# The front of a transformer tower's first attention: order of constants, anchor shifts, banks of the maxima

## The diff under test

The pooling stage computes both differences, then the anchor columns, then combines block 0, takes its moments, and combines block 1. GpSimd runs the pooling's constants ahead of the weight splits. The anchor vectors (each head's 32 features, times lam) are computed on every partition from broadcast inputs and folded into the query weights as six more columns of the value weights, so the values' product (now by every eighth token) gives the shifts as well; the products of line 1102 go. The turned scores read their keys by every eighth token to match. Head 0's natural products rotate over three pairs of banks. Tiles are laid differently: differences, gates and turned differences lie in tiles of later use, and the exponentials share the place of the input pairs.

```diff
 def pool_stage(...):
+    expo = sb("expo", [P, 4 * SEQ])
+    pairs = expo[:, 0:TILES * 2 * D].rearrange("p (t i d) -> p t i d", t=TILES, i=2)
+    diff, gate = (t[:, :, :].rearrange("p (g t) d -> p g t d", g=2) for t in (k.acc, k.xn))
+    diffT = k.xnT[:, :, :].rearrange("p g (j c) -> p g j c", j=KC)
...
-        difference(0)
+        for g in range(NBLK):
+            difference(g)
+        stage.idle_vector(dve)
+        combine(0)
+        stage.first_block(dve)
         for g in range(1, NBLK):
-            difference(g)
-            combine(g - 1)
-        combine(NBLK - 1)
+            combine(g)
 def attention0_stage(...):
+    DA = D + HEADS0
+    first_banks = banks(k, 2, 2), psN, banks(k, 0, 2)
...  sync
+        sp.dma_start(aw[:, :], anchor_w.rearrange("d h e -> (d h e)").partition_broadcast(P)).then_inc(s["anchor_in"], 16)
+        sp.dma_start(an[:, :], anchors.rearrange("h e -> (h e)").partition_broadcast(P)).then_inc(s["anchor_in"], 16)
+        sp.dma_start(lm[:, :], lam.partition_broadcast(P)).then_inc(s["anchor_in"], 16)
         sp.dma_start(wv[:, :, :], wv_dram).then_inc(s["v_in"], 16)
         wait(sp, s["setup"], 1)
-        for h in range(HEADS0):
-            (three transfers of aw, an, lm for each head)
...  tensor, make_values
+            wait(pe, s["anchor_made"], 1)
-                cols = slice((2 * n + u) * P, (2 * n + u + 1) * P)
+                cols = slice(2 * n + u, TOK, TPS)
-                    done = pe.matmul(k.psum[:, (6 + n) % 8, u * D:(u + 1) * D], x[:, cols], w[:, chunk, :], ...)
+                    done = pe.matmul(k.psum[:, (6 + n) % 8, u * DA:(u + 1) * DA], x[:, cols], w[:, chunk, :], ...)
-        def shifts(t):
...
+        def first_natural(t):
             if t == 0:
+                wait(pe, s["placed0"], 96)
+            if t == 1:
                 wait(pe, s["qk_low_ready"], 6)
+            if t == 2:
+                wait(pe, s["v_low"], TILES // 2)
+                wait(pe, s["shift_copied"], TILES // 2)
+            for blk in range(2):
+                wait(pe, s["top_ready"], 2 * (t - 3) + blk + 1)
+                pe.matmul(first_banks[t % 3][:, blk, :], q3[0:Q3, 0, slice(t, SEQ, TPS)], k3[0:Q3, 0, blk * BLOCK:(blk + 1) * BLOCK],
+                          start=True, stop=True).then_inc(s["nat_ready"], 1)
...  scores
-                done = pe.matmul(psX[...], k3[:, slot, kt * P:(kt + 1) * P], q3[...], ...)
+                done = pe.matmul(psX[...], k3[:, slot, slice(kt, SEQ, TPS)], q3[...], ...)
...
         for t in range(TPS):
-            natural(0, t, -STEPS)
-            shifts(t)
+            first_natural(t)
...  vector
+    def anchor_columns(dve):
+        own = Own(dve, s["anchor_own"])
+        wait(dve, s["anchor_in"], 3 * 16)
+        rows = aw[:, :].rearrange("p (d c) -> p d c", c=HEADS0 * 6)
+        own.step(dve.tensor_tensor(rows, rows, an[:, :].unsqueeze(1).to_broadcast([P, HD0, HEADS0 * 6]), ALU.mult))
+        own.step(dve.tensor_reduce(anchor[:, :, :], aw[:, :].rearrange("p (d h e) -> p h d e", h=HEADS0, e=6), AXX, ALU.add))
+        own.step(dve.tensor_tensor(anchor[:, :, :], anchor[:, :, :], wide(lm[:, :], HD0), ALU.mult))
+        wait(dve, s["wqk_in"], 8 * 16)
+        for j in range(2):
+            for first, heads, at in ((0, 4, 0), (4, 2, 8 * HD0)):
+                last = dve.tensor_tensor(anchored[:, j, first:first + heads, :],
+                                         wqk[:, j, at:at + heads * HD0].rearrange("p (h d) -> p h d", d=HD0), anchor[:, first:first + heads, :], ALU.mult)
+        own.step(last)
+        own.step(dve.tensor_reduce(wa[:, :, :], anchored[:, :, :, :], AXX, ALU.add))
+        own.step(dve.tensor_copy(wv_high[:, :, D:DA], wa[:, :, :]))
+        dve.tensor_tensor(wv_low[:, :, D:DA], wa[:, :, :], wv_high[:, :, D:DA].bitcast(F32), ALU.subtract).then_inc(s["anchor_made"], 1)
...  values_low
+            dve.tensor_copy(shift[:, :, tiles].rearrange("p h t -> p t h"), both[:, :, D:DA]).then_inc(s["shift_copied"], 1)
...  audio_tower
-                run(nc, [attention.early, pool, norm, attention, f0_weights.first_loads()])
+                pool.idle_vector, pool.first_block = attention.anchor_columns, lambda dve: norm.moments_of(dve, 0)
+                run(nc, [attention.setup, pool, attention.split, norm, attention, f0_weights.first_loads()])
```

More of the change, by code:

```diff
@@ L184, in pool_stage @@
     sb, sem = part.sbuf, part.semaphore
-    pairs = sb("pairs", [P, TILES, 2, D])
+    qk_high, qk_low = sb("qk_high", [P, 3 * SEQ], F32R), sb("qk_low", [P, 3 * SEQ], F32R)
     w = sb("w", [KP, KC, D])
-    spare = sb("spare", [P, 3 * SEQ])
-    diff, gate = (spare[:, n * 2 * TPB * D:(n + 1) * 2 * TPB * D].rearrange("p (g t d) -> p g t d", g=2, d=D) for n in range(2))
-    diffT = sb("diffT", [KP, 2, KC, BLOCK])
+    expo = sb("expo", [P, 4 * SEQ])
+    pairs = expo[:, 0:TILES * 2 * D].rearrange("p (t i d) -> p t i d", t=TILES, i=2)
+    diff, gate = (t[:, :, :].rearrange("p (g t) d -> p g t d", g=2) for t in (k.acc, k.xn))
+    diffT = k.xnT[:, :, :].rearrange("p g (j c) -> p g j c", j=KC)
     scaled = sb("scaled", [P, 2, TPB, D])
@@ L293, in pool_stage @@
     stage.done = tuple((h_ready, g + 1) for g in range(NBLK))
-    stage.spare = pairs[:, :, :, :].rearrange("p a b c -> p (a b c)"), spare[:, :]
+    stage.qk, stage.expo = (qk_high[:, :], qk_low[:, :]), expo[:, :].rearrange("p (n c) -> p n c", c=SEQ)
     return stage
@@ L590, in norm_stage @@
     stage.logits_read = (router_own, 1 if R.hidden else 2 + (R.logit_bias is not None)) if R else None
-    stage.choose, stage.early = choose, early
+    stage.choose, stage.early, stage.moments_of = choose, early, moments_of
     stage.ready = lambda signals: ready.extend(signals)
@@ L1003, in attention0_stage @@
     sb, sem = part.sbuf, part.semaphore
-    wv, wv_high, wv_low = sb("wv", [P, 2, D]), sb("wv_high", [P, 2, D], F32R), sb("wv_low", [P, 2, D], F32R)
+    DA = D + HEADS0
+    wv, wv_high, wv_low = sb("wv", [P, 2, D]), sb("wv_high", [P, 2, DA], F32R), sb("wv_low", [P, 2, DA], F32R)
     wqk = sb("wqk", [P, 2, 12 * HD0])
@@ L1007, in attention0_stage @@
     wo = sb("wo", [VR, HEADS0, D + 1])
-    aw, an, lm = sb("aw", [P, 2, 6]), sb("an", [P, 2, 6]), sb("lm", [P, 2])
-    anchor, anchor_block = sb("anchor", [P, 2]), sb("anchor_block", [P, 2, HEADS0])
-    qk_high, qk_low = (t.bitcast(F32R).rearrange("p (c n) -> p c n", c=3) for t in pool.spare)
+    an, lm, wa = sb("an", [P, HEADS0 * 6]), sb("lm", [P, HEADS0]), sb("wa", [P, 2, HEADS0])
+    qk_high, qk_low = (t.rearrange("p (c n) -> p c n", c=3) for t in pool.qk)
     q3, k3 = sb("q3", [Q3 + 1, QK_SLOTS, SEQ], F32R), sb("k3", [Q3 + 1, QK_SLOTS, SEQ], F32R)
@@ L1015, in attention0_stage @@
     column = sb("column", [P, 2, TPS], F32R)
-    expo = sb("expo", [P, SLOTS, SEQ])
+    expo = pool.expo
+    aw, anchor, anchored = sb("aw", [P, HD0 * HEADS0 * 6]), sb("anchor", [P, HEADS0, HD0]), sb("anchored", [P, 2, HEADS0, HD0])
     expo_high, expo_low = sb("expo_high", [P, SLOTS, SEQ], F32R), sb("expo_low", [P, SLOTS, SEQ], F32R)
@@ L1020, in attention0_stage @@
     psX, psN, psO = banks(k, 0, 4), banks(k, 4, 2), banks(k, 6, 2)
-    names = ("setup v_in v_split v_ready v_high v_low anchor_in own pool_own pool_turn wqk_in wqk_split wo_in proj_ready qk_high_ready qk_low_ready "
-             "placed0 placed1 placed2 anchor_made shift_ready shift_copied nat_ready top_ready top_made column_own column_ready row_in "
+    first_banks = banks(k, 2, 2), psN, banks(k, 0, 2)
+    names = ("setup v_in v_split v_ready v_high v_low anchor_in anchor_own anchor_made own pool_own pool_turn wqk_in wqk_split wo_in proj_ready qk_high_ready qk_low_ready "
+             "placed0 placed1 placed2 shift_copied nat_ready top_ready top_made column_own column_ready row_in "
              "scores_ready exp_ready high_ready low_ready weighed out_copied w_ready w_added low_by_dve setup_own").split()
@@ L1087, in make_values @@
             for u in range(2):
-                cols = slice((2 * n + u) * P, (2 * n + u + 1) * P)
+                cols = slice(2 * n + u, TOK, TPS)
                 passes = ((k.x_high, wv_high, 0), (k.x_low, wv_high, 0), (k.x_high, wv_low, 0), (k.x_tail, wv_high, 1), (k.x_tail, wv_low, 1))
                 for nth, (x, w, chunk) in enumerate(passes):
-                    done = pe.matmul(k.psum[:, (6 + n) % 8, u * D:(u + 1) * D], x[:, cols], w[:, chunk, :], start=(nth == 0), stop=(nth == 4))
+                    done = pe.matmul(k.psum[:, (6 + n) % 8, u * DA:(u + 1) * DA], x[:, cols], w[:, chunk, :], start=(nth == 0), stop=(nth == 4))
             done.then_inc(s["v_ready"], 1)
-        def shifts(t):
+        def first_natural(t):
             if t == 0:
+                wait(pe, s["placed0"], 96)
+            if t == 1:
                 wait(pe, s["qk_low_ready"], 6)
[L1098 to L1103, removed]
+            if t == 2:
[5 more added lines that the diff above has]
```

(35 more changed lines are left out.)

## The program it belongs to

```python
window = x[:, pairs of tokens]                       # (b, n, 2, 192)
weights = softmax(einsum('bnpc,cd->bnpd', window, w), axis=2)
h = sum(weights * window, axis=2)                    # pooling, 2048 -> 1024 tokens
x = layernorm(h)
q, k, v = (x @ W.T).reshape(b, t, 6, 32).transpose(0, 2, 1, 3)   # for Wq, Wk, Wv
scores = einsum('bhqd,bhkd->bhqk', q, k) * 32 ** -0.5
anchor_h = einsum('hde,he->hd', anchor_w, anchors)
scores = scores + (lam[None, :, None] * einsum('bhtd,hd->bht', q, anchor_h))[..., None]
h = h + (softmax(scores) @ v) @ Wo.T                 # heads put side by side
```

## The kernel as it stood

| what | before |
|---|---|
| median of 2 runs | 1097.57 us (1097.34 to 1097.8) |
| profiled execution | 1097.46 us |
| its span on the slowest core | 1095.6 us (cores 1087.6 to 1095.6) |
| TensorE busy, share of the span | 881.4 us, 80% |
| VectorE | 736.7 us, 67% |
| ScalarE | 484.9 us, 44% |
| GpSimd | 366.9 us, 33% |
| mean granted TensorE clock, slowest core | 0.854 of full |
| granted clock from 0 to 30 us, 60 to 80 us | 1.00, 0.50 |
| line 1115 (natural products), 0 to 90 us | 31 matmuls, 704 ns each |
| line 1102 (anchor products), 0 to 90 us | 64 matmuls, 285 to 390 ns each |

### One profiled run, no edit

One profiled execution on the slowest core, in us unless ns is written; L12 is line 12 of the kernel. 1 busy time (PEld: TensorE's weight loads), 2 busy tenths in 40 slices (PEclk: granted clock), 3 DMA queues, 4 the chain that ended last, 5 costly groups with the idle time before them and its releaser, 6 DMA issues. The chain is left out here.

```text
span 1095.6 us, 13086 instructions; the slowest of 8 cores (1087.6 to 1095.6 us)
## 1 busy us (share of the span) xinstructions
PE 881.4 (80%) x4304; PEld 694.4 (63%) x4304; DVE 736.7 (67%) x1719; ACT 484.9 (44%) x715; POOL 366.9 (33%) x498
## 2 busy tenths in 40 slices
PE   2699888859899999697999699948993777763896
PEld 2586555537788888646788648747882523432886
DVE  2757765566666666515666582587998589886796
ACT  1407665845233333111333320614542378893773
POOL 1007644748344540122330050043431112244220
PEclk9857987989899999899999899868997756565898
DMA  4121110202121100410100310021101000001340
GB/s 96 40 47 29 29 30 0 80 0 80 40 69 45 47 1 1 126 40 1 40 1 1 96 24 1 1 63 34 44 8 63 38 1 1 1 1 28 133 153 29
DMA packets 24227, 42.78 MB, mean 39 GB/s; under 512 B 11264, under 2 KB 15744, under 8 KB 24160
## 3 DMA queue, kind: packets, MB, share of 16 engines
q1 hardware_dynamic: 24160, 41.95, 13.4%
HBM read 37.00 MB, written 0.20 MB: 34 GB/s over the span
## 5 line engine op out<-in xcount | busy, mean ns | idle before, releaser
L835 PE MATMUL psum<-f_wb_split,f_hid_high 128*128 128x384 f32 x440 | 133.4, 368 | 10.7 <-DVE xn L935 8.5
L863 ACT ACTIVATE f_hid_high<-f_hid 128x512 fp32r<-128x512 f32 (+1 forms) x158 | 89.6, 567 | 73.8 <-DVE f_hid L889 70.0
L902 DVE TENSOR_TENSOR f_hid_low<-f_hid,f_hid_high 128x512 fp32r<-128x512 f32 (+1 forms) x158 | 103.1, 661 | 18.3 <-ACT f_hid_high L863 15.4
L889 DVE TENSOR_TENSOR f_hid<-f_silu,psum 128x512 f32<-128x512 f32 x78 | 53.6, 687 | 89.9 <-ACT f_silu L855 89.9
L837 PE MATMUL psum<-f_wb_split,f_hid_low 128*128 128x192 f32 x440 | 111.9, 254 | 0.0
L1353 POOL TENSOR_TENSOR a_expo_low<-a_expo,a_expo_high 128x1024 fp32r<-128x1024 f32 x36 | 92.9, 2598 | 49.9 <-ACT a_expo_high L1216 49.7
L835 PEld LDWEIGHTS psum<-f_wb_split,f_hid_high 128*128 128x128 f32 x440 | 84.7, 193 | 16.5 <-issue 13.7
L855 ACT ACTIVATE f_silu<-psum 128x512 f32<-128x512 f32 x78 | 46.7, 599 | 104.8 <-PE psum L317 104.8
L837 PEld LDWEIGHTS psum<-f_wb_split,f_hid_low 128*128 128x128 f32 x440 | 86.0, 195 | 1.4
L317 PE MATMUL psum<-x_high,f_wa_high 128*128 128x512 f32 x188 | 77.1, 410 | 10.0 <-DVE f_hid L889 7.8
L1283 DVE TENSOR_REDUCE a_tops<-psum 128x1 f32<-128x512 f32 x96 | 62.0, 685 | 33.3 <-PE psum L1115 32.9
(11 more groups left out here) (376 smaller groups left out, 2247.8 us busy)
## 6 DMA issues: line engine op xcount, KB each, us to landing
f_w_wa<-in_f_in SPq DMA_DIRECT2D x21, 768.0 KB, 5.2
f_w_wb<-in_f_out SPq DMA_DIRECT2D x8, 576.0 KB, 5.6
f_w_wb<-in_f_out SPq DMA_DIRECT2D x13, 288.0 KB, 2.8
f_w_wa<-in_f_in SPq DMA_DIRECT2D x8, 256.0 KB, 2.7
po_pairs<-in_x SPq DMA_DIRECT2D x2, 768.0 KB, 8.7
a_q<-po_pairs SPq DMA_DIRECT2D x12, 128.0 KB, 2.4
a_k<-po_pairs SPq DMA_DIRECT2D x12, 128.0 KB, 2.4
f_w_wb<-in_f_out SPq DMA_DIRECT2D x8, 192.0 KB, 2.4
```

The source lines that it names most:

```text
L835: pe.matmul(psD[:, s % OUT_SLOTS * tpb + t, 0:2 * D], hid_high[:, s % 2, f, cols], wb_split[:, e2, f].rearrange("p a b -> p (a b)"), start ...
L863: act.activation(hid_high[:, s % 2, f, :], hid[:, n % HID_SLOTS, :], ACT.Copy).then_inc(high_ready, 1)
L889: dve.tensor_tensor(hid[:, n % HID_SLOTS, :], silu[:, n % 2, :], psA[:, 2 * (n % 2) + 1, 0:block], ALU.mult).then_inc(chunk_ready, 1)
L902: dve.tensor_tensor(hid_low[:, s % 2, f, :], hid[:, slot, :], hid_high[:, s % 2, f, :].bitcast(F32), ALU.subtract).then_inc(hidden, 1)
```

## Expected

The prediction took chains of waits, not a busy engine, to bound the kernel where the change acts. Gains of 6.2 + 0.5 + 11.8 = 18.5 us took 1097.6 to 1079 us, with 1074 to 1086 in 8 of 10 cases.

## On the chip

Change in run time: -0.82%.

| | before | with the change |
|---|---|---|
| median of all runs | 1098.27 us (17 runs) | 1087.76 us (18 runs) |
| ratio to before | | 0.9918 (0.9886 to 0.995) |
| profiled execution | 1097.46 us | 1096.49 us |
| its span on the slowest core | 1095.6 us | 1094.4 us |
| median span of the eight cores | 1091.4 us | 1080.1 us |

By the ratio the change brings 9.0 us (0.82% of 1098.27; 5.5 to 12.5 us by its interval); 18.5 us were forecast. In some executions the cores of one die are granted a lower clock; cores 4 and 5 of the profile after are such, so its slowest core says little, and two of the experiments have no usable ratio.

A forecast was written before the change was run, and what follows sets the result against it.

The forecast's parts named there:

- the sum: Whole kernel: gains of 6.2, 0.5 and 11.8 us, together 18.5 us, all ahead of the exponentials.
- the pooling's end: Front of the kernel: first combination 6.2 us earlier, block 0 moments 0.5 us more; first value product 6.7 us earlier.
- The weight loads of the value products: Value products before head 0's maxima: no term for their strided loads; change in their time forecast as 0.
- the new strided loads of keys, the six further columns and the copies hide: Key loads, value products and four small copies: the added work hides behind other work and costs nothing.
- The start of the anchor columns: VectorE before the first combination: starts near 17 us, works 4.9 us, combination near 22; gain about 6.2 us.
- The moments of block 0: VectorE in the pooling: they fill the short wait before the second combination, about 0.5 us more.
- The identity first: GpSimd before the weight splits: block 1's transposes start at 12.2 us, not about 22.5; sigmoids 10.3 us earlier.
- The maxima: Head 0, without anchor products, on six banks: maxima run back to back in 10.3 us; scores move 11.8 us earlier.
- The way to the other side: Broadcasts landing past 40 us hold up VectorE, strided key loads slow every score step: about 1112 us; over 2% slower, chance 0.02.
- All ahead of the exponentials, hence kept: From first scores to the kernel's end: the whole 18.5 us gained earlier carries through to the kernel's time.

## Review

### Why the prediction was wrong, and what was right in it

The change made the kernel 9.0 us faster (ratio 0.9918, 0.9886 to 0.995), by less than half of the 18.5 us forecast. The main cause of the gain: head 0's row maxima no longer wait for the anchor products. From its first maximum to the first scores go 15.2 us instead of 28.2. Two things ahead of the maxima took about half of what the sum promised: the value products, which the prediction had left out, took 5.0 us more, and the pooling's end, held up by the anchor columns, came 1.8 us earlier instead of 6.7.

**The weight loads of the value products: the step that failed outright.** The prediction said that the new strided loads of keys, the six further columns and the copies hide. For the value products, which by the change load every eighth token as well, it had no term: they stood in the sum at nothing, without a reason. Their columns now lie 32 bytes apart, a load takes 338 ns instead of 192, and the 40 products took 9.3 us instead of 4.3. With neighbouring tokens put back in those products alone (values then belong to other tokens than the scores), and still 198 columns, they took 4.3 us, the first scores came 6.3 us earlier and the ratio to before was 0.9846 (0.9817 to 0.9875). So the six columns did hide. The keys' loads hid too: with neighbouring keys as well the ratio was 0.9854 (0.9831 to 0.9877), no better.

The trace before had the number: the products that take queries by every eighth token had loads of at least 312 ns, the scores with neighbouring keys loads of 186. The two rows, both of the kernel before:

```profile
L1115 PEld LDWEIGHTS psum<-a_k,a_q x96: 312/316/344, 54.0 to 196.4; 96*128 96x128 f32 x96
```

```profile
L1127 PEld LDWEIGHTS psum<-a_q,a_k x96: 186/191/337, 82.3 to 223.9; 97*128 97x128 f32 x96
```

At half clock the two look alike: there neighbouring loads take 308 to 334 ns (before the change, 82 to 90 us, three cores), while the spread loads of the value products took 338 at either level. I compared the two where both ran at half clock. So the minimum, not a row from a slow stretch, tells the two apart. The Trainium skill, "SBUF — State Buffer", section "Door 1: The DMA port swizzle", speaks of lines of 16 bytes in SBUF, and of a penalty for each access that goes to a new line; here each column of a spread load does, and the trace agrees, 338 ns against 192, though no run separates this from another effect of the stride. The Trainium skill, "TensorE: Matmul & The Clock Gate", section "LDWEIGHTS", gives a load about P / 1.2 ns for P columns, an estimate of 107 for 128 columns, which fits the pace of 0.11 us of the neighbouring loads and not the 0.24 of the spread ones.

**The start of the anchor columns: a term mis-sized.** The forecast had VectorE start them near 17 us, work 4.9 us and begin the first combination near 22, a gain of 6.2 us. The work was 4.86 us, as estimated. But the three loads were there only at 20.65: the smallest, 3 KB, was issued at 12.89, after the eight loads of query and key weights, whose issuing alone took SyncE 9.67 us, and behind 590 KB of broadcasts. Such a load took 7.5 us to land on core 7, where those of the anchors took 1.6 before. The gain was 1.6 us. Without the anchor columns the combination started at 17.8 us instead of 25.5 and the first scores 7.2 us earlier, so this wait and this work were all that held it. With those loads issued first 2.0 us of it came back: VectorE then ran its four small products beside GpSimd's splits of the weights, in 3.02 us instead of 0.77. The moments of block 0, put in the wait before the second combination, were to bring 0.5 us more, and at most 0.2 came.

The reference shows that none of this work is needed: a query's shift is the same for all its keys, and a softmax does not change by it. The change moved and reshaped work that, apart from rounding, has no part in the result.

**The identity first** was right as a mechanism: TensorE starts at 10.03 instead of 20.71, and block 1's transposes at 12.1, for 12.2 forecast. The first sigmoid came 9.0 us earlier in the mean of the cores, for 10.3. With the splits put ahead again the first scores came 5.4 us later than with the change; up to 3.7 of these come from the value weights, which now land later than before.

**The maxima** were right: 9.65 us for 16, forecast 10.3; from the first maximum to the first scores 13.0 us gained, forecast 12.1. With one pair of banks instead of three, but without the anchor products, it took 18.1 us: 10.1 us of the gain are the products, 2.9 the banks.

**The way to the other side** that the prediction named did not come: the broadcasts landed at 20.65 and not past 40 us, and the strided keys slowed no score step.

**"All ahead of the exponentials, hence kept"** was too simple. The first scores came 9.6 us earlier, and the stretch from there to the attention's last addition shrank too, from 153.9 to 149.3 us, though none of its work is less. No step of the prediction had this, so 4.6 us of the gain at the attention's end are luck as far as the forecast goes. Three windows of core 0 in it, before and then after (busy us of each engine, granted clock, DMA share):

```profile
140.00:160.00 20.00, 16.38 (x50) 10.72 (x49) 11.87 (x22) 10.58 (x11) 7.84 (x5) 0.74 0.18 40
160.00:180.00 20.00, 16.97 (x62) 11.01 (x61) 15.01 (x26) 13.20 (x15) 16.23 (x10) 0.91 0.01 1
180.00:200.00 20.00, 18.39 (x64) 12.23 (x63) 10.78 (x21) 12.24 (x14) 9.07 (x8) 0.83 0.16 44
```

```profile
140.00:160.00 20.00, 17.04 (x66) 12.26 (x66) 14.10 (x24) 13.17 (x15) 11.46 (x10) 1.00 0.19 40
160.00:180.00 20.00, 17.98 (x55) 12.34 (x53) 13.17 (x22) 10.82 (x11) 12.25 (x5) 0.74 0.00 1
180.00:200.00 20.00, 17.74 (x74) 12.58 (x75) 11.00 (x17) 18.12 (x21) 16.44 (x11) 1.00 0.30 109
```

TensorE ran 41.5 us of this stretch at half clock (granted 0.50) in the mean before and 31.5 after. Over the 64 core traces of all eight kernels the stretch is longer by 0.27 us for each us at half clock (correlation 0.86), so 10 us of it make 2.7 of the 4.6. This is read from the traces; no run set the clock by itself. Why the clock falls less often after the change, and where the other 1.9 us come from, stays open. Spread keys did not shorten it: with neighbouring keys as well, and 36.4 us at half clock, the stretch took 152.0 us.

After the attention nothing moved (855.6 and 856.3 us, the second without cores 4 and 5). The time of the slowest core fell by 9.0 us, though the marks give 14.2 us at the end of the attention. The marks are of one execution each; over several executions the mean span of a core fell by 10.2 us, from 1089.4 to 1079.2. How the rest divides between that one execution and the slowest core is not shown.

### What to carry to other kernels

Before a change has the operand that is loaded as weights read with a stride, list every product that it touches, compare load durations by their minimum, at the same clock, and ask whether the product behind the load is long enough to cover it: 512 columns covered 328 ns, 198 columns did not, and 40 products cost 5 us. Work put into an idle spot of an engine is only free when its inputs are there: look at when its last small load lands, not when it is issued, and at what the neighbouring engine does in that spot. Before work is moved, ask whether the result needs it at all; here the shifts cancel in the softmax. And when a chain is shortened, add up the links ahead of it again; here the maxima gained 13 us and started 3.4 us later.

### What the runs showed of the hardware

- A weight load of 128 columns 32 bytes apart took 338 ns against 192 for neighbouring ones at full clock; pace of the products 0.24 and 0.11 us. At half clock the spread load still took 338, and the pace was still 0.24; neighbouring ones took 308 to 334.
- A product of 512 columns covered spread loads of 328 ns; one of 198 columns did not.
- VectorE's small products with two SBUF inputs took 3.00 to 3.02 us for four beside GpSimd's split and 0.77 alone, on all eight cores; a cast of 12 elements 0.82 and 0.17; a reduction 0.55 both times.
- A load of 3 KB, issued behind others on the same queue, landed after 7.5 us, or 12.0 when issued right behind the input and a broadcast of 576 KB; before the change loads of 0.1 KB landed in 1.6 (all on core 7).
